# Third layer of a twelve-layer decoder: second expert product turned around, residual by an identity product, shorter norm

**Profile.** The page is one execution under the profiler, slowest core; times in us unless marked ns, Lnnn a source line. Parts: engine busy times, 40 slices in busy tenths (PEclk is TensorE's granted clock), DMA queues, the critical chain, the costliest instruction groups (busy, mean ns, idle before and its releaser), DMA issues. The chain is left out here.

```text
span 1299.3 us, 20538 instructions
## 1 busy us (share of the span) xinstructions
PE 896.1 (69%) x7122; PEld 626.4 (48%) x7122; DVE 754.1 (58%) x1975; ACT 359.2 (28%) x825; POOL 343.3 (26%) x507
## 2 busy tenths in 40 slices
PE   5469899973544556776679998329999408139974
PEld 4336567751433433444346665318888403116653
DVE  2647647886999946873847775500101036868922
ACT  1113243323545532220023332003434202012310
POOL 4222311223323233754013332250000340022411
PEclk9959989995767656775889998558989756558965
DMA  9500001100000000000000000017979100000000
GB/s 311 190 1 2 2 17 33 43 7 0 1 1 1 2 1 1 1 1 1 1 1 2 2 2 2 8 37 207 280 222 267 55 18 1 0 0 3 2 1 16
DMA packets 68679, 56.43 MB, mean 43 GB/s; under 512 B 5499, under 2 KB 57981, under 8 KB 68338
## 3 DMA queue, kind: packets, MB, share of 16 engines
q1 hardware_dynamic: 67058, 53.46, 13.8%
q0 software_dynamic: 1536, 1.86, 0.5%
HBM read 50.30 MB, written 6.29 MB: 44 GB/s over the span
## 5 line engine op out<-in xcount | busy, mean ns | idle before, releaser
L629 POOL TENSOR_SCALAR moments<-moments 128x1 f32<-128x1 f32 x56 | 15.0, 268 | 295.2 <-DVE moments L1227 294.6
L1694 DVE COPY shifted<-ps_scores 128x128 f32<-128x128 f32 x32 | 9.3, 292 | 136.5 <-PE ps_scores L2417 136.5
L1010 ACT ACTIVATE probsT<-ps_turn 128x1024 f32<-128x1024 f32 x64 | 65.4, 1022 | 83.7 <-PE ps_turn L2126 83.7
L1954 PE MATMUL ps_turn<-identf,shifted 128*128 128x128 f32 x136 | 34.3, 424 | 73.0 <-DVE shifted L1391 72.2
L1142 ACT ACTIVATE shifted<-ps_scores,cols_sb 128x64 f32<-128x64 f32 x256 | 59.0, 316 | 85.8 <-PE ps_scores L2408 85.8
L2300 PE MATMUL ps_turn<-identf,x_all 128*128 128x128 f32 x40 | 11.4, 465 | 102.7 <-DVE x_all L1507 102.7
L2417 PE MATMUL ps_scores<-w,shifted 128*64 128x128 f32 x512 | 75.8, 295 | 6.0 <-ACT shifted L1142 6.0
L2115 PE MATMUL ps_scores<-arena,qT_slot 32*128 32x512 f32 x256 | 76.9, 678 | 0.0
L2408 PE MATMUL ps_scores<-arena,w 128*128 128x64 f32 x512 | 74.5, 295 | 0.8 <-DVE arena L1687 0.8
L2126 PE MATMUL ps_turn<-identf,shifted 128*128 128x128 f32 x512 | 72.9, 287 | 2.7 <-DVE shifted L1258 2.7
L1264 DVE RECIPROCAL recip_z<-ps_out 128x128 f32<-128x128 f32 x40 | 38.2, 955 | 62.7 <-PE ps_out L2143 53.8
(11 more groups left out here) (420 smaller groups left out, 2176.6 us busy)
## 6 DMA issues: line engine op xcount, KB each, us to landing
w<-in_w_l SPq DMA_DIRECT2D x144, 256.0 KB, 3.9
mats_sb<-in_mats SPq DMA_DIRECT2D x1, 3137.5 KB, 13.9
x_rows<-work SPq DMA_DIRECT2D x1, 2048.0 KB, 9.3
shifted<-x_rows SPq DMA_DIRECT2D x8, 256.0 KB, 4.3
y_rows<-shifted SPq DMA_DIRECT2D x32, 64.0 KB, 4.1
xT_all<-in_xT SPq DMA_DIRECT2D x1, 512.0 KB
x_all<-in_x SPq DMA_DIRECT2D x1, 512.0 KB
ctxT_all<-in_ctxT SPq DMA_DIRECT2D x1, 512.0 KB, 6.0
```

What stands on the lines that cost most here:

```text
L1010: act.activation(probsT[:, 8 * p:8 * p + 8, :], ps_turn[:].rearrange("p n (h q) -> p (n h) q", h=4), ACT.Exp, scale=c.scale).then_inc(prob ...
L1954: last = pe.transpose(ps_turn[:, k % 2, h * S:(h + 1) * S], shifted[:, w * k + h, :], identf[:])
```

**Timings so far.**

- time, median of 3 runs: 1305.43 us (1291.06 to 1307.63)
- time of the profiled execution: 1301.16 us
- its span in the trace: 1299.3 us
- mean granted TensorE clock: 0.773 of full speed
- busy: TensorE (PE): 896.1 us, 69%
- busy: VectorE (DVE): 754.1 us, 58%
- busy: ScalarE (ACT): 359.2 us, 28%
- busy: GpSimd (POOL): 343.3 us, 26%
- the experts of layer 2, by the timeline: from 165.7 us (first product) to 293.5 us (last addition to `mixed`)

**Reference program.**

```python
logits = x_flat @ router_w
gate_vals, gate_idx = jax.lax.top_k(logits, TOP_K)          # TOP_K = 2 of 8
gate_w = jax.nn.softmax(gate_vals, axis=-1)
gates = jnp.zeros_like(logits).at[jnp.arange(N)[:, None], gate_idx].set(gate_w)
h = jax.nn.gelu(jnp.einsum('nd,edf->enf', x_flat, w1) + b1[:, None, :], approximate=False)   # 128 -> 512
out = jnp.einsum('enf,efd->end', h, w2) + b2[:, None, :]                                     # 512 -> 128
res = x_flat[None, :, :] + out
mu = jnp.mean(res, axis=-1, keepdims=True)
var = jnp.mean(jnp.square(res - mu), axis=-1, keepdims=True)
normed = (res - mu) * jax.lax.rsqrt(var + LN_EPS)
expert_out = normed * gamma[:, None, :] + beta[:, None, :]
y = jnp.einsum('end,ne->nd', expert_out, gates)
```

**Change tried.** The second product has a 128 x 128 block of w2 stationary and 512 tokens of the hidden values moving, so its sums have features on the partitions. A fifth product, the identity against `xT_all`, adds the residual in the same bank. ScalarE copies the bank to `sumT0` in SBUF and adds b2 there as a bias by partition. TensorE turns the four 128 x 128 blocks back by transposes into `ps_out` and `ps_proj`, for both halves of an expert in the middle of the next expert's first product, for the last expert after its second product. VectorE reads mean and variance from those banks, subtracts the mean and multiplies by rstd times gate in one operation for each block, multiplies by gamma and adds to `mixed`. The broadcast load of b2 is gone; b2 comes as 8 columns of `cols`. The lines that carry it:

```diff
@@ -91,7 +91,7 @@
          ("L3f.W", 128), ("L3f.p", 32), ("L3f.sim", 4), ("L3f.d", R_ALL), ("L3f.u", 128)]
 COLS = [("L0x.vb", 1), ("L2x.vb", 1), ("L3x.vb", 1), ("L0x.qb", 1), ("L0x.kb", 1), ("L1x.qb", 1), ("L1x.kb", 3), ("L2x.qb", 1), ("L2x.kb", 1),
-        ("L3x.qb", 1), ("L3x.kb", 1), ("L2f.b1", MOE_E * FC),
+        ("L3x.qb", 1), ("L3x.kb", 1), ("L2f.b1", MOE_E * FC), ("L0f.b2", L0_E),
         ("L3a.psib", 2), ("L3a.gateb", 1), ("L3a.omega", 1), ("L3a.loggamma", 1), ("L3f.bp", 1)]
 ROWS = [("L0x.ob", 128), ("L1x.vb", 384), ("L2x.ob", 128), ("L3x.ob", 128),
@@ -393,7 +392,9 @@
         w2_0 = sb("w2_0", [P, 2, FC, D])
         b1_0 = sb("b1_0", [P, 2, FC])
         hidden0 = work[:].rearrange("p (h f t) s -> p h f (t s)", h=2, f=FC)
-        res0 = shifted[:, 0:B, :].rearrange("p (h t) d -> p h t d", h=2)
+        part0 = shifted[:, 0:B, :].rearrange("p (h t) d -> p h t d", h=2)
+        sumT0 = shifted[:, B:2 * B, :].rearrange("p (h t) s -> p h t s", h=2)
+        sum_banks = [ps_out[:], ps_proj[:]]
         stats0 = sb("stats0", [P, 4, 6])
         mom0 = sb("mom0", [P, 4, 2])
         var0 = sb("var0", [P, 2, 4])
@@ -818,6 +818,7 @@
                                pattern=[[1, P]], channel_multiplier=-1).then_inc(consts2_ready, 1)
             for s in (gelu2, down2, y_copied):
                 pool.sem_inc(s, CR2)
+            pool.sem_inc(read0, CREDIT)
             for s in y_stored:
                 pool.sem_inc(s, 16)
@@ -1123,6 +1124,13 @@
                                            bias=b1_0[:, s, f:f + 1]).then_inc(gelu0, 1)
                     if isinstance(e, int) and e == 0:
                         copy_gates()
+                    for half in range(2):
+                        act.wait_ge(down0, 2 * e + half + 1)
+                        if not isinstance(e, int) or e:
+                            act.wait_ge(sum_turned, 2 * e + half - 1)
+                        act.nop(nofuse=True)
+                        act.activation(sumT0[:, half, :, :], ps_turn[:, half, :].rearrange("p (t s) -> p t s", t=4),
+                                       ACT.Identity, bias=cols[:, bass.ds(e + COL_AT["L0f.b2"][0], 1)]).then_inc(sum_copied, 1)
                 over_experts0(act, step)
             def experts2():
@@ -1550,17 +1558,10 @@
                 def step(e, s, turn):
                     for half in range(2):
-                        r = res0[:, half, :, :]
-                        at = 16 * e + 8 * half + 1
-                        if not isinstance(at, int) or at > 1:
-                            dve.wait_ge(norm0_step, at - 1)
-                        dve.tensor_tensor(r, x_all[:, 4 * half:4 * half + 4, :], spread(b2_e[:, e, :], 1, 4),
-                                          ALU.add).then_inc(norm0_step, 1)
-                        dve.wait_ge(norm0_step, at)
-                        dve.wait_ge(down0, 2 * e + half + 1)
-                        dve.tensor_tensor(r, ps_turn[:, half, :].rearrange("p (b d) -> p b d", b=4), r,
-                                          ALU.add).then_inc(read0, 1)
-                        dve.wait_ge(read0, 2 * e + half + 1)
+                        u = part0[:, half, :, :]
+                        r = sum_banks[half].rearrange("p (t d) -> p t d", t=4)
+                        at = 10 * e + 5 * half
+                        dve.wait_ge(sum_turned, 2 * e + half + 1)
                         for t in range(4):
                             last = dve.bn_stats(stats0[:, t, :], r[:, t, :])
                         last.then_inc(norm0_step, 1)
@@ -1571,20 +1572,24 @@
                         last.then_inc(norm0_step, 1)
                         dve.wait_ge(norm0_step, at + 2)
                         dve.tensor_scalar(var0[:, half, :], mom0[:, :, 1], 1e-6, None, ALU.add).then_inc(var0_ready, 1)
-                        dve.tensor_tensor(r, r, spread(mom0[:, :, 0], 2, D), ALU.subtract).then_inc(norm0_step, 1)
-                        dve.wait_ge(norm0_step, at + 3)
-                        dve.tensor_tensor(r, r, spread(gamma_e[:, e, :], 1, 4), ALU.mult).then_inc(norm0_step, 1)
                         dve.wait_ge(rstd0_ready, 2 * e + half + 1)
                         dve.tensor_tensor(scale0[:], rstd0[:, half, :], gates0[:, 4 * half:4 * half + 4, e],
                                           ALU.mult).then_inc(norm0_step, 1)
+                        dve.wait_ge(norm0_step, at + 3)
+                        dve.nop(nofuse=True)
+                        for t in range(4):
+                            last = dve.tensor_scalar(u[:, t, :], r[:, t, :], mom0[:, t, 0:1], scale0[:, t:t + 1],
+                                                     ALU.subtract, ALU.mult)
+                        last.then_inc(read0, 1)
+                        dve.wait_ge(read0, 2 * e + half + (CREDIT + 1))
+                        dve.tensor_tensor(u, u, spread(gamma_e[:, e, :], 1, 4), ALU.mult).then_inc(norm0_step, 1)
+                        dve.wait_ge(norm0_step, at + 4)
+                        m = mixed[:, 4 * half:4 * half + 4, :]
+                        dve.tensor_tensor(m, m, u, ALU.add).then_inc(norm0_step, 1)
                         dve.wait_ge(norm0_step, at + 5)
-                        dve.tensor_tensor(r, r, spread(scale0[:], 2, D), ALU.mult).then_inc(norm0_step, 1)
-                        dve.wait_ge(norm0_step, at + 6)
-                        m = mixed[:, 4 * half:4 * half + 4, :]
-                        dve.tensor_tensor(m, m, r, ALU.add).then_inc(norm0_step, 1)
                 over_experts0(dve, step)
-                dve.wait_ge(norm0_step, 16 * L0_E)
+                dve.wait_ge(norm0_step, 10 * L0_E)
             def gates_over_threshold():
                 done = [0]
@@ -2322,9 +2327,20 @@
                                          mat("L0f.beta", rows_=L0_E), start=True, stop=True)
                     last.then_inc(beta_summed, 1)
+                def turn_sum(n, half):
+
+                    pe.wait_ge(sum_copied, n)
+                    pe.wait_ge(read0, n + (CREDIT - 2))
+                    for t in range(4):
+                        last = pe.transpose(sum_banks[half][:, t * D:(t + 1) * D], sumT0[:, half, t, :], identf[:])
+                    last.then_inc(sum_turned, 1)
+
                 def step(e, s, turn):
                     pe.wait_ge(w0_loaded[s], 48 * turn + 48)
                     for half in range(2):
+                        if half and (not isinstance(e, int) or e):
+                            for h in range(2):
+                                turn_sum(2 * e + h - 1, h)
                         for f in range(FC):
                             at = 8 * e + 4 * half + f - 3
                             if not isinstance(at, int) or at > 0:
@@ -2336,15 +2352,18 @@
                     for half in range(2):
                         pe.wait_ge(gelu0, 8 * e + 4 * half + 4)
                         if not isinstance(e, int) or e:
-                            pe.wait_ge(read0, 2 * e + half - 1)
-                        for t in range(4):
-                            y = ps_turn[:, half, t * D:(t + 1) * D]
-                            for f in range(FC):
-                                last = pe.matmul(y, hidden0[:, half, f, t * P:(t + 1) * P], w2_0[:, s, f, :],
-                                          start=(f == 0), stop=(f == FC - 1))
-                        last.then_inc(down0, 1)
+                            pe.wait_ge(sum_copied, 2 * e + half - 1)
+                        for f in range(FC):
+                            pe.matmul(ps_turn[:, half, :], w2_0[:, s, f, :], hidden0[:, half, f, :], start=(f == 0),
+                                      stop=False)
+                        pe.matmul(ps_turn[:, half, :], identf[:], xT_all[:, 4 * half:4 * half + 4, :], start=False,
+                                  stop=True).then_inc(down0, 1)
+                    if isinstance(e, int) and e == 0:
+                        pe.wait_ge(acc_ready, 2)
                 over_experts0(pe, step)
+                for h in range(2):
+                    turn_sum(2 * L0_E - 1 + h, h)
             def experts1():
                 L = 5
                 for b in range(B):
```

More of the change, by code:

```diff
@@ L381, in build @@
         gamma_e = sb("gamma_e", [P, L0_E, D])
-        b2_e = sb("b2_e", [P, L0_E, D])
         gate_in = sb("gate_in", [P, B, 8])
@@ L411, in build @@
         var0_ready, rstd0_ready = sem("var0_ready"), sem("rstd0_ready")
-        norm0_step = sem("norm0_step")
+        norm0_step, sum_copied, sum_turned = sem("norm0_step"), sem("sum_copied"), sem("sum_turned")
         gates1 = sb("gates1", [P, B, 8])
@@ L512, in _ @@
             sp.dma_start(keyvalid[:], ins["keyvalid"].partition_broadcast(P)).then_inc(ld_masks, 16)
-            for held, name in ((gamma_e, "gamma_e"), (b2_e, "b2_l0")):
-                sp.dma_start(held[:], ins[name].rearrange("(e d) -> e d", e=L0_E).partition_broadcast(P)).then_inc(ld_gamma, 16)
```

(7 more changed lines are left out.)

**Estimate beforehand.** The prediction took TensorE to bound the middle of the layer. Eight experts' 17.6 us and 4.7 us at the layer's end made +22 us: 1305 + 22 = 1327 us, range 1314 to 1341 in 8 of 10 cases.

**Effect.** Change in run time: +1.5%.

| | before | after |
|---|---|---|
| time, median | 1300.01 us (4 runs, 1291.06 to 1307.63) | 1321.06 us (4 runs, 1312.07 to 1321.78) |
| time of the profiled execution | 1301.16 us | 1312.07 us |
| its span | 1299.3 us | 1310.4 us |
| granted TensorE clock, mean | 0.773 | 0.782 |
| from the first expert product to the first transpose of `x_all` | 133.7 us | 154.0 us |

The changed kernel is slower: ratio 1.0147, 95% interval 1.0075 to 1.0218. So the loss is clear of noise, and whether it is over 2% is not decided.

What follows compares the result with a forecast made beforehand.

Steps and rivals of the forecast that it cites:

- TensorE bounds the middle of the layer, so VectorE's saving is worth nothing there: Middle of the layer: TensorE busy 14.00 of 14 us, VectorE having 11.27 us of work, so VectorE's saving gains nothing.
- Fewer and wider matmuls save next to nothing, since a column costs nearly the same: Second product on TensorE: 16 wide records at 6.9 us in place of 64 at 7.2 us, only 0.3 us less.
- The identity product adds 1.7 us and the transposes 0.9 us an expert, 14.1 to 16.4 us in all: TensorE's work per expert: 2.3 us more, or 17.6 us for eight experts, the last one's transposes left to the end.
- The tail grows by 4.7 us because both halves are turned after both products and a half's chain gets longer: End of the layer, last matmul to finished `mixed`: about 12.8 us in place of 8.1, with about 6 us a half.
- the forecast's own terms (4.7 + 0.4 + 0.7): VectorE's half: 4.7 us statistics to last addition, 0.4 for four operations replacing one, 0.7 for gamma after waiting for rstd.
- No new waits for TensorE, as VectorE's two halves fit under an expert: Expert loop: VectorE's two chains, 12 us per expert, fit under TensorE's 16.4 us, so TensorE should have no new waits.
- The sum, +22 us, 1327 us, slower by less than 2%: Whole kernel: 1305 + 22 = 1327 us; chance 0.62 within 2%, 0.35 slower and 0.03 faster by over 2%.
- The rival, that the later layers' clock gives the time back: Later layers, at a granted clock of 0.5 to 0.9: a slightly higher grant gives back 22 us, for 1304 us.

**Why the prediction was right, and where its terms were off.**

The main cause of the loss is TensorE's added work in a stretch where TensorE is the limit: the identity product and the transposes took an expert from 14.01 to 16.33 us, 16.3 and 17.6 us up to the layer's last product in two traces of the changed kernel. The rest, 4.0 us, is a longer tail, the time from the layer's last product to the first transpose of `x_all`, in which TensorE waits for VectorE. Undoing only the identity product, with its addition done by VectorE, brought TensorE's last product 13.7 us forward, counted from the layer's first product with both at full clock, and took the kernel from 1322.35 to 1308.15 us.

**TensorE bounds the middle of the layer, so VectorE's saving is worth nothing there.** Right. After the change VectorE's work in a 14 us stretch fell from 11.27 to 8.71 us and TensorE stayed busy for 14.00 of 14 at a granted clock of 1.00. Where the identity product and the transposes were left out as well and VectorE kept its smaller work (8.41 us of 14), an expert took 13.73 us, just TensorE's 32 records at 0.43. The shorter norm put alone into the old kernel does not test this step, since there it made VectorE's chain longer (below); the time did not fall (1307.54 against 1301.66 us; ratio 1.0038, interval 0.9991 to 1.0084).

**Fewer and wider matmuls save next to nothing, since a column costs nearly the same.** Right: 64 records of 128 columns took 7.14 us, 16 records of 512 columns 6.87 us. With the second product turned around, ScalarE's copy and the short norm, but no identity product and no transposes (so without the residual and the turning back), an expert took 13.73 us in place of 14.01 and the kernel 1298.89 us against 1301.66, no difference clear of noise.

**The identity product adds 1.7 us and the transposes 0.9 us an expert, 14.1 to 16.4 us in all.** Right: 1.72 and 0.88 us, 14.01 to 16.33 us. Over the layer, forecast +17.6 us, the first trace of the changed kernel shows +16.3 and the second +17.6. The first is short because the kernel before, and the second trace of the changed one, each ran at 1.2 GHz for part of the first expert's second product (granted 0.81 from 178 to 187 us in the kernel before, 1.00 in the first trace after); that was worth about 1.7 us in the kernel before (8.87 us for 64 records in place of 7.14). That the second trace agrees with the forecast to the tenth is partly luck: both of its sides happened to lose about the same to the clock.

**The tail grows by 4.7 us because both halves are turned after both products and a half's chain gets longer.** Right in mechanism, a little large in size: 14.1 to 18.1 us, +4.0. A half of VectorE's chain was forecast at about 6 us and took 5.8; the forecast's own terms (4.7 + 0.4 + 0.7) make 5.8 too, and rounding them up twice gave 0.4 of the 0.7 us too much. The rest is copy and transposes, put at 0.8 us: VectorE started 0.48 us after the last product, as the first half was copied while TensorE made the second. Two sizes inside the 5.8 us were off and nearly cancelled: the four operations that read the turned sums follow each other at 0.34 us, not 0.27 (about 0.3 us more for the four), and GpSimd's power took 1.01 us, not 1.38. By an estimate from these rows, 2.3 of the 4.0 us are the longer chain (two halves from statistics to the last addition, 5.8 against 4.7 us each) and 1.7 the later start, less the additions that VectorE no longer makes. With the transposes out and VectorE free to start on a half as soon as it is copied, the tail was 14.5 us.

**No new waits for TensorE, as VectorE's two halves fit under an expert.** Right: they took 12.0 us of 16.33. The trace shows no wait in the loop, and with the identity product taken out TensorE moved up by the full 13.7 us though every hand-off to ScalarE and VectorE stayed.

**The sum, +22 us, 1327 us, slower by less than 2%.** Measured +21.1 and +20.7 us by the medians, +20.3 and +21.7 us by the stage of the two traces. The time itself, 1321.06 us, lies 6 us under the forecast one, nearly all of it because the forecast started from 1305 us, the median of three runs, where four gave 1300.01. The measured 1.5% (interval 0.75 to 2.18%) is under 2%, but not clear of it.

**The rival, that the later layers' clock gives the time back.** It did not in the median. In the first profiled execution the later layers did give a part back: +20.0 us at the end of the layer had become +10.9 at the end of the run. The second one gave nothing back. Whether the clock did it in the first, and whether the change had a part in that, no run here shows. One execution's total is therefore a poor judge of this change; the stage is a better one.

The prediction had the longer chain of the shorter norm (subtraction and scale in one operation for each block, gamma after them) as terms of the tail (0.4 and 0.7 us a half). What it did not say is what that chain does in a loop with less room. Put alone into the old kernel, the short norm lengthened the stage by 5.6 us: the subtraction and the gamma product used to run during GpSimd's power and now come behind it, a half took VectorE 7.01 us in place of 6.16 and an expert 14.62 us against TensorE's 14.01, and the lag came out after the last product. In the full change the loop has room for it (12.0 us of 16.33), and it costs only in the tail.

**What to carry to other kernels.**

Count a matmul's columns, not its instructions: making the moving side four times wider gained 4% of the product (7.14 to 6.87 us), while an identity product and transposes that exist only to feed another engine cost 2.6 us of TensorE for each expert, on the engine that was the limit. Before shortening another engine's chain, look at what it did while it waited for a third one; fewer passes there lengthened a half from 6.16 to 7.01 us. And compare stages counted from their own first instruction, and look at the granted clock in them: here that resolved 1.7 us, while whole executions of one kernel lay 18 us apart.

**What the hardware showed that was not expected.**

GpSimd's 128 x 4 power took 1.38 or 1.39 us in every one of its 16 calls in the old kernel, where VectorE ran the subtraction and the gamma product, both with two SBUF operands, beside it. It took 1.01 to 1.03 us in every call in the kernels where VectorE stood still meanwhile. The last call of the old kernel, and one of the changed kernel:

```profile
290.26 0.68 DVE L1574 TENSOR_TENSOR shifted<-shifted,mom 128x512 f32<-128x512 f32 x1
290.43 1.38 POOL L805 TENSOR_TENSOR rstd<-var,minus_half 128x4 f32<-128x4 f32 x1 [4.77 <-DVE var L1573]
290.98 0.69 DVE L1576 TENSOR_TENSOR shifted<-shifted,gamma_e 128x512 f32<-128x512 f32 x1
...
303.44 1.01 POOL L805 TENSOR_TENSOR rstd<-var,minus_half 128x4 f32<-128x4 f32 x1 [5.75 <-DVE var L1574]
```

The Trainium skill, "SBUF — State Buffer", section "SBUF: two separate sides", says that VectorE, with two SBUF inputs, and a GpSimd operation that reads SBUF take turns on a shared pair of ports under an exclusive lock. The traces agree in direction, with 0.37 us; no run here changed only what VectorE did meanwhile.

A two-scalar operation on 128 columns of float32 took 341 ns from SBUF (in the kernel with the short norm alone) and 402 ns from PSUM (in the changed kernel), medians, 61 ns more. A 512-column addition took 692 ns on average both ways, with one operand in PSUM and with both in SBUF. The Trainium skill, "VectorE: DVE Perf Modes", section "Mode 2×_2P — use both read ports for one tensor", says that two results a cycle for a single float32 source are for SBUF alone, as PSUM has one VectorE read port; both figures are in line with that, but no run here isolates the rate.

A transpose shows as 272 ns on average, but the eight of an expert follow each other every 0.11 us at full clock (222.95 to 223.83), so the pace and not the length is its price when they stand in a row.
